# Moving the second chunk's sum, gate, silus and first decay between two turns of a fused Mamba, attention and expert kernel

### What does this kernel compute?

```python
xc, z = jnp.split(jnp.einsum('btc,ec->bte', xr, W_in), 2, axis=-1)   # 2 x 256 channels
xc = jax.nn.silu(conv4(xc) + conv_b)                                 # 4 taps over time
x_dbl = jnp.einsum('btd,ed->bte', xc, W_xproj)                       # dt_in, Bm, Cm
dt = jax.nn.softplus(jnp.einsum('btr,dr->btd', dt_in, W_dt) + b_dt)
dA = jnp.exp(jnp.einsum('btd,ds->btds', dt, A))
dBu = jnp.einsum('btd,bts->btds', dt * xc, Bm)
h = dA_t * h + dBu_t;  y = jnp.einsum('bds,bs->bd', h, C_t)          # scan over time
y = (y + xc * D_skip) * jax.nn.silu(z)
out = jnp.einsum('btd,cd->btc', y, W_out)
out = out * jax.lax.rsqrt(jnp.mean(out * out, axis=-1, keepdims=True) + 1e-06) * ln_w
t = out + res;  t = t + attention(layer_norm(t));  t = t + experts(layer_norm(t))
```

### What does the change do?

Seven things change, all in the turns.

- `front`, DVE and PE: `sum_up(1)` writes lnT instead of xc[:, 1]; the gate reads lnT and stands behind the second convolution; chunk 1 is projected into banks 6 and 7 instead of 0 and 1, so that it needs no sum, and attention's output projection goes to banks 4 and 5.
- `front`, ACT and PE: the silu of z's chunk 0 stands ahead of the copy xd and that of chunk 1 behind it; both z projections go through banks 0 and 1, and the second stands ahead of the matmuls of dt on PE. The output projection and its eight squares stand behind dt's first chunk.
- `front`, DVE: dt and u of chunk 0 stand ahead of the RMS norm. The addition of x leaves DVE: PE adds x_tok by a second set of eight matmuls with the identity, and ACT copies the sum to x_sum.
- `front`, ACT: the first decay and the copy to x_sum stand ahead of the layer norm's apply.
- The variance of the group norm moves to step 0 and its apply to step 1.
- LOW_AT becomes 2, MAX_FROM and MAX_TO 7 and 9; with them UNIT_FROM becomes 11 (UNIT_TO stays 30) and every other constant tied to LOW_AT moves by one step.
- The first half of the keys is negated at the start of step 7, ahead of its dBu and scan, and the loads of q_stack wait for q's parts alone.

The changed lines, without their surroundings:

```diff
@@ -297,10 +297,10 @@
-        LOW_AT = 1
+        LOW_AT = 2
-        MAX_FROM, MAX_TO = 5, 7
+        MAX_FROM, MAX_TO = 7, 9
@@ -341,7 +341,7 @@
-        parts_out = sig("parts_out", 32)
+        parts_out = [sig(f"parts_out{i}", 16) for i in range(2)]
@@ -614,18 +614,18 @@
-                        sp.dma_start(parts_dram[i], part[:, :, :]).then_inc(parts_out.sem, 16)
+                        sp.dma_start(parts_dram[i], part[:, :, :]).then_inc(parts_out[i].sem, 16)
+                        sp.wait_ge(parts_out[i].sem, parts_out[i].at(n, 16))
-                    sp.wait_ge(parts_out.sem, parts_out.at(n, 32))
@@ -845,13 +845,18 @@
-                        act.wait_ge(y_ready[ck].sem, y_ready[ck].at(m, 1))
+                        if ck == 0:
+                            act.wait_ge(y_ready[0].sem, y_ready[0].at(m, 1))
+                        else:
+                            act.wait_ge(y_summed.sem, y_summed.at(m, NC_))
+                    if m is not None:
+                        act.wait_ge(y_ready[ck].sem, y_ready[ck].at(m, 1))
-                    nc.scalar.activation(in_jt(z_act[:, ck, :]), by_tj(wide(2 * ck)), ACT.Silu).then_inc(silu_done.sem, 1)
+                    nc.scalar.activation(in_jt(z_act[:, ck, :]), by_tj(wide(0)), ACT.Silu).then_inc(silu_done.sem, 1)
@@ -864,25 +869,31 @@
-                    nc.scalar.activation(oT[:, :], wide(6), ACT.Relu, bias=proj_b_sb[:, 0:1]).then_inc(att_ready.sem, 1)
+                    nc.scalar.activation(oT[:, :], wide(4), ACT.Relu, bias=proj_b_sb[:, 0:1]).then_inc(att_ready.sem, 1)
+                    silu_z(0)
+                    act.wait_ge(xd_up.sem, xd_up.at(f, 1))
+                    nc.scalar.copy(xd[:, :], wide(2)).then_inc(xd_ready.sem, 1)
+                    silu_z(1)
+                    absolute(0)
+                    exp_of(f, 0)
+                    ln_of(f, 0)
-                    act.wait_ge(xd_up.sem, xd_up.at(f, 1))
-                    nc.scalar.copy(xd[:, :], wide(2)).then_inc(xd_ready.sem, 1)
-                    absolute(0)
-                    exp_of(f, 0)
-                    ln_of(f, 0)
-                    silu_z(0)
-                    silu_z(1)
+                    if m is not None:
+                        decay(f, 0)
+                    act.wait_ge(gn_tok_up.sem, gn_tok_up.at(f, 1))
+                    if m is not None:
+                        act.wait_ge(ln1_var.sem, ln1_var.at(m, 1))
+                    nc.scalar.copy(x_sum[:, :, :], tokens(6)).then_inc(xs_ready.sem, 1)
@@ -890,7 +901,7 @@
-                if f is not None:
+                if m is None and f is not None:
@@ -1077,7 +1088,7 @@
-                return nc.vector.scalar_tensor_tensor(xc[:, ck, :], xc[:, ck, :], d_skip_sb[:, ck:ck + 1], wide(0),
+                return nc.vector.scalar_tensor_tensor((xc[:, 0, :], lnT[:, :])[ck], xc[:, ck, :], d_skip_sb[:, ck:ck + 1], wide(0),
@@ -1097,7 +1108,7 @@
-                    src = wide(2 * (1 - ck))
+                    src = wide((2, 6)[ck])
@@ -1147,17 +1158,23 @@
-                    dve.wait_ge(y_summed.sem, y_summed.at(m, NC_))
-                    nc.vector.tensor_tensor(in_tj(conv_acc[:, 1, :]), by_jt(xc[:, 1, :]), by_jt(z_act[:, 1, :]),
-                                            ALU.mult).then_inc(y_ready[1].sem, 1)
+                if m is not None:
+                    dve.wait_ge(y_summed.sem, y_summed.at(m, NC_))
+                    nc.vector.tensor_tensor(in_tj(conv_acc[:, 1, :]), by_jt(lnT[:, :]), by_jt(z_act[:, 1, :]),
+                                            ALU.mult).then_inc(y_ready[1].sem, 1)
+                if f is not None:
+                    dve.wait_ge(dt_abs.sem, dt_abs.at(f, 1))
+                    nc.vector.tensor_scalar(dt_sb[:, 0, :], wide(2), b_dt_sb[:, 0:1], 0.0, ALU.add, ALU.max).then_inc(dt_relu0.sem, 1)
+                    low_part(0, fthen)
+                    dt_and_u(0)
@@ -1168,23 +1185,11 @@
-                if f is not None:
-                    dve.wait_ge(dt_abs.sem, dt_abs.at(f, 1))
-                    nc.vector.tensor_scalar(dt_sb[:, 0, :], wide(2), b_dt_sb[:, 0:1], 0.0, ALU.add, ALU.max).then_inc(dt_relu0.sem, 1)
-                if m is not None:
+                    dve.wait_ge(xs_ready.sem, xs_ready.at(m, 1))
-                if f is not None:
-                    low_part(0, fthen)
-                    dt_and_u(0)
-                if m is not None:
-                if f is not None:
-
-                    dve.wait_ge(x_in.sem, x_in.at(f, 16))
-                    dve.wait_ge(gn_tok_up.sem, gn_tok_up.at(f, 1))
-                    nc.vector.tensor_tensor(x_sum[:, :, :], x_tok[:, :, :], tokens(6), ALU.add).then_inc(xs_ready.sem, 1)
@@ -1201,7 +1206,6 @@
-                    group_var(f + 1)
@@ -1221,7 +1225,14 @@
+                def negate_keys(half):
+                    dve.wait_ge(stacks_in[half].sem, stacks_in[half].at(n, 16 * NSTK))
+                    nc.vector.tensor_scalar(k_neg[:, 4 * half:4 * half + 4, :], k_stack[0:KST, 4 * half:4 * half + 4, 0:HALF],
+                                            -1.0, None, ALU.mult).then_inc(k_neg_ready.sem, 1)
+
+                    if n is not None and i == MAX_FROM:
+                        negate_keys(0)
@@ -1230,8 +1241,6 @@
-                        if i == 0:
-                            dve.wait_ge(silu_done.sem, silu_done.at(m, 2 * NC_))
@@ -1245,6 +1254,8 @@
+                        group_var(f)
+                    if f is not None and i == 1:
@@ -1252,11 +1263,8 @@
-                            if j in (0, PER_ACC - 2):
-                                half = min(j, 1)
-                                dve.wait_ge(stacks_in[half].sem, stacks_in[half].at(n, 16 * NSTK))
-                                nc.vector.tensor_scalar(k_neg[:, 4 * half:4 * half + 4, :], k_stack[0:KST, 4 * half:4 * half + 4, 0:HALF],
-                                                        -1.0, None, ALU.mult).then_inc(k_neg_ready.sem, 1)
+                            if j == PER_ACC - 2:
+                                negate_keys(1)
@@ -1439,41 +1447,49 @@
+                if f is not None:
+                    if m is not None:
+                        pe.wait_ge(xs_ready.sem, xs_ready.at(m, 1))
+                    project_in(6, 1).then_inc(xz_up.sem, 1)
+                if n is not None:
-                if n is not None:
-                    over_spans(6, proj_w_sb[:, :], oT).then_inc(proj_up.sem, 1)
+                    over_spans(4, proj_w_sb[:, :], oT).then_inc(proj_up.sem, 1)
-                    project_in(0, 1).then_inc(xz_up.sem, 1)
+                    project_in(0, 2).then_inc(xz_up.sem, 1)
+                    pe.wait_ge(silu_done.sem, silu_done.at(f, 1))
+                    x_project(0)
+                    pe.wait_ge(conv_done.sem, conv_done.at(f, 2))
+                if f is not None:
+                    pe.wait_ge(silu_done.sem, silu_done.at(f, 2))
+                    x_project(1).then_inc(xd_up.sem, 1)
+                    pe.wait_ge(silu_done.sem, silu_done.at(f, NC_ + 1))
+                    project_in(0, 3).then_inc(xz_up.sem, 1)
+                    pe.wait_ge(xd_ready.sem, xd_ready.at(f, 1))
+                    over_spans(2, w_dt_sb[DT0:P, 0:P], xd[DT0:P, :]).then_inc(dt_up.sem, 1)
-                    for ck in range(NC_):
-                        pe.wait_ge(silu_done.sem, silu_done.at(f, ck + 1))
-                        last = x_project(ck)
-                    last.then_inc(xd_up.sem, 1)
-                    pe.wait_ge(xd_ready.sem, xd_ready.at(f, 1))
-                    over_spans(2, w_dt_sb[DT0:P, 0:P], xd[DT0:P, :]).then_inc(dt_up.sem, 1)
-                    project_in(0, 2).then_inc(xz_up.sem, 1)
+                    pe.wait_ge(x_in.sem, x_in.at(f, 16))
-                        last = nc.tensor.transpose(PS[0:TT, 6 * BANK + k * C:6 * BANK + (k + 1) * C], xnT[:, k * TT:(k + 1) * TT], ident[:, :])
+                        o = PS[0:TT, 6 * BANK + k * C:6 * BANK + (k + 1) * C]
+                        nc.tensor.matmul(o, xnT[:, k * TT:(k + 1) * TT], ident[:, :], start=True, stop=False)
+                        last = nc.tensor.matmul(o, ident[0:TT, 0:TT], x_tok[:, k, :], start=False, stop=True)
-                    pe.wait_ge(dt_relu0.sem, dt_relu0.at(f, 1))
-                    project_in(2, 3).then_inc(xz_up.sem, 1)
-                    pe.wait_ge(silu_done.sem, silu_done.at(f, NC_ + 1))
+                    pe.wait_ge(silu_done.sem, silu_done.at(f, 2 * NC_))

```

### Where does the old version spend its time?

How to read it: one execution, slowest core, us unless ns; L and a number is a source line. 1 busy time by engine, 2 the same in 40 slices (tenths; PEclk the granted TensorE clock), 3 DMA queues, 4 the chain that set the end, 5 groups by cost and what they waited for, 6 DMA issues and landing times. The chain is left out here.

```text
span 1783.4 us, 21758 instructions
## 1 busy us (share of the span) xinstructions
PE 1210.5 (68%) x7072; PEld 520.4 (29%) x7072; DVE 1381.3 (77%) x2336; ACT 1089.9 (61%) x1993; POOL 702.1 (39%) x399
## 2 busy tenths in 40 slices
PE   5124577867786678667876787578847864884991
PEld 2002231242224222422233223222323222222871
DVE  4798788988898889888988988798879973401575
ACT  3432767676767677667757776677677844663430
POOL 3364235524561356225622553256324640000354
PEclk8555688978898789878996899689968996895996
DMA  2441634145414641363228231814072405003541
GB/s 68 158 138 28 187 56 158 38 168 102 149 47 141 129 146 41 122 158 123 64 69 210 74 113 42 228 57 138 23 193 84 139 10 111 2 1 94 164 128 51
DMA packets 94021, 185.08 MB, mean 104 GB/s; under 512 B 15512, under 2 KB 48564, under 8 KB 93908
## 3 DMA queue, kind: packets, MB, share of 16 engines
q1 hardware_dynamic: 92500, 180.41, 35.0%
q0 software_dynamic: 1408, 3.29, 0.6%
HBM read 146.47 MB, written 36.86 MB: 103 GB/s over the span
## 5 line engine op out<-in xcount | busy, mean ns | idle before, releaser
L1242 DVE TENSOR_TENSOR_SCAN hst<-dA,PS 128x800 f32<-128x800 f32 x256 | 466.2, 1821 | 36.8 <-ACT dA L924 3.6
L975 ACT ACTIVATE probs<-PS 128x400 f32<-128x400 f32 x800 | 343.6, 526 | 119.5 <-PE PS L1542 119.4
L1542 PE MATMUL PS<-q_stack,k_stack 99*128 99x400 bf16 (+1 forms) x896 | 238.4, 358 | 88.7 <-ACT probs L975 41.7
L924 ACT ACTIVATE dA<-dt_rep,a_sb 128x775 f32<-128x775 f32 x256 | 245.6, 962 | 74.4 <-DVE hst L1242 62.9
L1237 DVE TENSOR_TENSOR PS<-u_rep,b_rep 128x800 f32<-128x800 f32 x256 | 267.5, 1045 | 19.0 <-DMA u_rep<-u_dram 6.5
L965 ACT ACTIVATE probs<-PS 128x400 f32<-128x400 f32 x400 | 201.7, 504 | 120.1 <-PE PS L1509 97.5
L1263 DVE CUSTOM_DVE_ANT_0 probs<-PS,probs 128x400 f32<-128x400 f32 x400 | 219.7, 573 | 42.6 <-PE PS L1514 17.2
L1527 PE MATMUL PS<-probs,v_ext 128*32 128x400 f32 (+1 forms) x1792 | 206.1, 538 | 30.7 <-DVE o_raw L1284 24.1
L1508 PE MATMUL PS<-k_stack,q_stack 96*128 96x400 bf16 (+1 forms) x448 | 142.4, 354 | 96.7 <-DVE k_neg L1258 96.7
L794 POOL TENSOR_TENSOR dt_sb<-hst,c_rep 128x800 f32<-128x800 f32 x72 | 135.8, 1886 | 153.5 <-DVE PS L1237 153.5
L727 POOL TENSOR_TENSOR norm_r<-norm_r,neg_half 100x8 f32<-100x8 f32 x24 | 40.8, 1702 | 390.6 <-DVE norm_r L1030 371.9
(11 more groups left out here) (223 smaller groups left out, 2093.8 us busy)
## 6 DMA issues: line engine op xcount, KB each, us to landing
b_rep<-b_dram SPq DMA_DIRECT2D x64, 400.0 KB, 3.5
c_rep<-c_dram SPq DMA_DIRECT2D x64, 400.0 KB, 3.8
dt_rep<-dt_dram SPq DMA_DIRECT2D x64, 400.0 KB, 6.3
u_rep<-u_dram SPq DMA_DIRECT2D x64, 400.0 KB, 6.3
q_stack<-parts_dram SPq DMA_DIRECT2D x96, 100.0 KB, 4.7
k_stack<-parts_dram SPq DMA_DIRECT2D x96, 100.0 KB, 6.2
dt_dram<-dt_sb SPq DMA_DIRECT2D x16, 400.0 KB, 3.5
u_dram<-sp_l SPq DMA_DIRECT2D x16, 400.0 KB, 3.8
```

The lines of the kernel that those rows point to most:

```text
L924: nc.scalar.activation(dA[:, i % NDA, :].rearrange("p (j t) -> p j t", t=T)[:, :, 1:T], dt_rep[:, gi, :].rearrange("p (j t) -> p j t", t=T ...
L975: nc.scalar.activation(probs[:, j % NPROB, :], bank(4 + j % 3, HALF), ACT.Exp, scale=ATT_SCALE).then_inc(probs_ready.sem, 1)
L1242: nc.vector.tensor_tensor_scan(hst[:, i % 2, :], dA[:, i % NDA, :], dbu, 0.0, ALU.mult, ALU.add).then_inc(scan_done.sem, 1)
L1542: last = nc.tensor.matmul(bank(4 + j % 3, HALF)[strip], k_stack[:, h, kt * P:kt * P + strip.stop - strip.start], q_stack[:, h, q0:q0 + HAL ...
```

### How long did it take before?

| | us |
|---|---|
| three runs, median | 1782.02 |
| lowest and highest | 1781.24, 1786.52 |
| the profiled execution, whole | 1784.96 |
| its span in the trace | 1783.4 |

### What was predicted before the run?

DVE was taken as the bound, so a change pays where DVE stands idle. -2.95 a turn over seven turns (-20.7), with turn 8, the first `front` and turn 0's steps, makes -25.0: 1757 us, range 1743 to 1775.

### Faster or slower?

The kernel now needs 1.3% less time.

| | before | after |
|---|---|---|
| median, us | 1784.23 (4 runs, 1781.24 to 1786.52) | 1761.08 (4 runs, 1756.47 to 1764.64) |
| ratio, 95% interval | | 0.987 (0.984 to 0.990) |
| the profiled execution, its span | 1784.96, 1783.4 | 1760.88, 1759.3 |

What follows compares the result with a forecast made beforehand.

Steps and rivals of the forecast that it cites:

- the signs that were named: If right: no DVE idle ahead of negation and tile 0, first dBu about 36.6 after last scan, full turns 181.4.
- First half of `front`: Convolution, silus, dt and u of the turn's start: u ends at 372.8 against 376.31, 3.5 us earlier.
- Second half: Output projection to attention's norm in `front`: pays the early gain back; with the first three steps +0.2 us a turn.
- The keys: Loads and negation before the maxima: last key lands 3 us earlier, waits for it and PE's first tile go, -3.8 a turn.
- rival 3: The queue's drain sets the keys' landing, so their wait stays and only PE's 2.15 goes: 1772 us, chance 0.09.
- PE's clock in the tiles: In the maxima PE starts cold, may stop briefly two tiles ahead, its slow stretch ends later: +0.3, bounds 0 and +0.9.
- The units: The 100 units behind the maxima: phase shortens 5.65 for 6.0 of scans taken out, +0.35 a turn, bounds -2.6 and +6.0.
- Rival 1: The units' chain on PE and ACT binds whatever DVE does: +5.65 in seven turns, 1796 us, chance 0.09.
- Turn 0: First `front` ends in exp and ln without a silu table between, -1.2 us; turn 0's steps +0.3 for the variance.
- Turn 7: Counted among the seven turns (1 to 7) that each gain the full turn's -2.95 us.
- Turn 8: Its wait of 13.39 us for the keys loses 3.4 through the earlier loads.
- The rule on tables: ACT's table switches ahead of the squares cost 1.28 us each, without the Trainium skill's 1.38 drain (estimated 17 us more).

Runs made afterwards that it cites:

- the run with the decay behind: The changed kernel with the first decay and its table load back behind the apply of the layer norm: 1770.8 us, ratio 0.996.
- `front` alone: The changed kernel with LOW_AT, MAX_FROM, MAX_TO, the keys' negation and the waits for stored parts as before: 1780.5 us, ratio 1.0006.
- Run without the split: The changed kernel, but q's loads wait for both stores (q's and k's parts) again: 1765.6 us, ratio 0.9925.
- The nine extra matmuls: The changed kernel with nine unread 128 x 112 matmuls on PE at tile 27, in its idle gap during step 8's dBu and scan: 1746.6 us, ratio 0.9816.
- the run one step later: The changed kernel with the 100 units laid from step 12 instead of 11: 1777.8 us, ratio 0.9982.

### Why was the prediction right, and where its steps were not?

The time, 1757 against 1761 measured, was right, and so was the sign. As a difference it is -25.0 against -23.2, since the median of the kernel before moved by 2.2 with its fourth run. Of the signs that were named, the full turns have 181.3 (181.4 was given) and tile 0 waits for nothing, but a wait is left at the negation. Step by step:

- **First half of `front`: right.** u ends 4.0 earlier (3.5 was given); the copy xd, the absolute value and the output projection start within 0.5 of the times given.
- **Second half: right in sum, wrong in one cause.** dBu is 2.0 earlier (1.2 given); the apply of attention's norm starts 35.3 after the last scan (35.7) and was not held, as the run with the decay behind showed. `front` alone moves a full turn by nothing. But the waiting at scan 1 (2.0, given as 1.5) was taken as the norm's chain. The run with the second decay early shows that they were one decay's place on ACT.
- **The keys: the term that failed.** -3.8 a turn was predicted, and +0.3 for the clock; keys and maxima together gave -1.5. The wait for PE's first tile (2.15) did go. The wait for the last key went from 1.66 to 1.14 a turn, not to 0, and in turn 8 from 13.39 to 13.26 instead of 3.4 less. The step that failed is "the last key lands 3 earlier": it landed 0.6 earlier. That step took an earlier start for an earlier landing, while the store and every load then took longer on engines that were busy anyway. It was rival 3, given 0.09, and three quarters of its price came true (11.3 of 15.0 us). Run without the split, the waits are 0.7 a turn longer.
- **PE's clock in the tiles: mechanism seen, place and size missed.** I looked for it only at the start of the maxima (+0.3, up to +0.9), where the first 25 tiles came out 0.3 shorter instead, and called its cause a short stop. It came between the halves, at 1.3 to 2.8 us a turn, where the moved `sum_states` no longer filled the gap. In the full turns this cost more than the keys' wait that stayed. I had followed the fold that leaves the units (step 9's) and not the one that leaves the maxima (step 5's). The nine extra matmuls took the loss away.
- **The units: inside the bounds.** -1.1 instead of +0.35. The first two copies wait for nothing, the third waits 1.56 and the fourth mostly 0.2 (0.5 to 1 was given for both). Rival 1 did not happen, but the run one step later shows how near it was.
- **Turn 0: -7.6, given as -0.9.** The reasoning saw one table load. It overlooked that the first `front` makes both chunks' exp and ln one behind the other, so that the silus of z (4.2) and the matmuls that waited for them (1.7) stood in the middle of its path; PE's clock gave 2.4 more in this profile, which seven of ten kernels with the same turn 0 do not repeat.
- **Turn 7: +1.0, given as -2.95.** It has no next sample, so nothing but scan 0 lies between u and attention's norm: scan 1 waits 5.26 for its decay and stands 8.3 behind scan 0, 42.7 after the last scan, and the units, 1.5 shorter there than in other turns before, did not gain. The sum had given turn 7 the gain of a full turn without looking at it. **Turn 8: +1.2, given as -3.4**: the 3.4 was the keys' step again, and the +1.2 is a slow last fold, which comes and goes between executions.

The misses of turns 0, 7 and 8 come to -6.7, +4.0 and +4.6 and partly cancel, to +1.9. The full turns were right to 0.2, from -2.0 too much at the keys, 1.4 too little at the units and 0.7 too little in `front`. So the close total is in part luck: a turn 0 better than foreseen, and in this profile better than usual, paid for turns 7 and 8. That `front` is neutral and the steps carry the full turns was shown by taking each alone.

**The rule on tables.** The table loads of the kernel after say what the one row of before said: in 42 of 53 ACT goes on within 0.05 us behind the load, and in the other 11 it waits for a DMA, for DVE or for PE. Exp and ln in the same turn:

```profile
354.97 1.28 ACT L909 ACT_TABLE_LOAD   x1
356.26 0.87 ACT L909 ACTIVATE sp_e<-sp_e 128x800 f32<-128x800 f32 x1
357.15 1.28 ACT L913 ACT_TABLE_LOAD   x1
358.44 0.87 ACT L913 ACTIVATE sp_l<-sp_e 128x800 f32<-128x800 f32 x1
```

The load starts 0.02 behind the instruction before it and the next one 0.01 behind the load. The Trainium skill ("ScalarE: Activation LUTs", What ACT_TABLE_LOAD costs) adds 1.38 of drain to the 1.28; no drain shows here, and the squares came when the sum without it had them (359.22, 22.8 after the last scan; 23.2 was given).

### What carries over to other kernels?

When work moves in an order, look at what it leaves behind on the engine that it leaves: a fold that stood in PE's gap between the halves of the maxima was worth 1.3 to 2.8 us a turn there, though DVE and not PE bounds the steps. An earlier issue is an earlier landing only while the DMA engines have room: here 2.5 us earlier at the start came out as 0.6 at the end. And before a wait is put down to a chain, ask what else could be made in the idle time of the engine named: one decay moved across one wait gave 14 us.

### What did the runs show of the hardware?

- An idle stretch of PE of 2.13 us, with 0.56 and 0.36 shortly before and some 17 us of nearly steady work ahead of that, was followed by a stretch at 1.2 GHz in all 49 turns that had it (seven kernels); filled with matmuls, in none of 28. One of 1.28 in the same place (the three kernels with the steps of before) was followed by none in 21.
- Where PE had two idle stretches with ten matmuls between them, the second 1.21 us, a stretch at 1.2 GHz followed in the four turns in which the first was 1.04 to 1.41 us, and not in the three in which it was 0.33 to 0.57.
- The slow stretch between the halves lasted three to six tiles of 1.0 us in the changed kernel, with the same work on PE in every turn. The runs do not show what decides its length.
- A 600 KB store that took 2.8 us to land took 3.3 to 3.4 beside twelve loads of 100 KB from the same queue in seven turns, and 4.4 in the eighth.
